# Gate weights of a perceiver layer's FFN in eight loads of 2 MB instead of sixteen of 1 MB

## The chip, the cores and the metric

One Trainium2 chip; the program runs on all 8 of its cores, with no exchange between them. The time is that of the slowest core, in microseconds (us). Each core has its own engines: TensorE (PE, with its weight load PEld), VectorE (DVE), ScalarE (ACT), GpSimd (POOL) and SyncE (SP), which here does nothing but start DMAs. MB is 1024 KB here where a load's size is meant.

## The reference

One layer on x of 4 x 128 x 1024, all in float32. Core n computes half (64) of the rows of batch n // 2.

```
x = x + xattn(layernorm(x))   # keys and values: 2048 rows of ctx, the last 128 replaced by projections of x
x = x + lattn(layernorm(x))   # 16 heads of linear attention with decay, q, k, v and out projections 1024x1024
x = x + ffn(layernorm(x))

def weight_quant(w):
    s = 1.0 / clip(mean(abs(w)), 1e-5, None)
    return clip(round(w * s), -1.0, 1.0) / s

def ffn(x):                   # w_gate, w_up: 4096x1024, w_down: 1024x4096
    h = silu(bit_linear(x, w_gate)) * bit_linear(x, w_up)
    return bit_linear(rms_norm(h, ln_weight), w_down)
```

`bit_linear` rounds its weights with `weight_quant`. No weight can be rounded before the mean of the absolute values of its whole matrix is known, so each of the three FFN matrices (16 MB) is read, summed, and only then rounded.

## The kernel before

**Units.** All big operands come in by DMAs that SP issues. An "a" unit is 128 rows of 1024 float32, so 512 KB in rows of 4 KB; it goes into a slot of a ring. a0 to a7 are the weights of the cross attention's q (UQ), a8 to a11 and a16 to a19 those of k (UK), a24 to a27 and a32 to a35 those of v (UV), all from `wx`; a12 to a15, a20 to a23, a28 to a31 and a36 to a38 are the context (UC, from `ctx`); a39 to a70 are the linear attention's weights (from `wl`). An "f" unit is 128 rows of 2048 float32, 1 MB in rows of 8 KB, and has its own room in SBUF: f0 to f15 are the gate matrix, f16 to f31 up, f32 to f47 down. Such a room is kept until the unit has been summed, rounded (`w16`) and made ternary (`tern`), all in place.

**SP's order.** `dma_order()` makes one list: the a units in the order LOADS, and ahead of the n-th of them each f unit whose number in GATE_BEFORE (UP_BEFORE, DOWN_BEFORE) is n. SP goes through the list. Ahead of an a unit it waits until PE has used the unit that held the slot before (`unit_used`, L337). A gate unit waits for nothing, apart from f14 and f15, which wait for the first eight uses.

```
GATE_BEFORE = [1, 6, 12, 13, 13, 16, 20, 21, 22, 23, 24, 26, 28, 28, 28, 28]
```

**The cross attention** goes over four blocks of 512 keys. PE first projects q (a0 to a7, L871). For block b it multiplies scores (`scores(b)`, L916), projects four units of k or v (L871), and then, in `block_values(b)`, transposes the probabilities (L923, once ACT has made their exponential, L473) and, for each of four context units, transposes the unit of the next block (L891) and multiplies the unit of this one into the values (L938), which frees its slot. DVE takes the block's scores to a running maximum (`negmax`, L679), on which the exponential waits.

**The gate weights beside it.** Units 1, 4, 5, 6, 7, 9, 10, 14 and 15 are summed on DVE (L579), the others on ACT (L415), each at a point that a table names: DVE sums f1, f4, f5, f6, f7 and f9 after the keys of block 0 (ahead of block 1's maximum), and f10, f14 and f15 ahead of block 2's. DVE adds up all sixteen (`tot`, L589), does block 2's maximum, and PE spreads the mean over the partitions with a product of `ones` and `tot` (L949), which stands after the first two v units, a24 and a25. DVE then makes `wscale` (L596), and from there ACT (L426) and DVE (L609, L613) round the gate weights, which frees rooms for the up weights, and so on to the end.

**Waits.** Each gate unit has its own semaphore, `ffn_landed[f]`, on which `wait_ffn` waits.

Of the kernel before, what the change touches and what calls it, by code (L numbers as in the profile page):

```python
# [10 lines left out]
F32 = mybir.dt.float32  # L11
# [7 lines left out]
P = 128  # L19
# [47 lines left out]
NG = 16  # L67
GATE, UP, DOWN = 0, NG, 2 * NG
NF = 3 * NG
# [23 lines left out]
def dma_order():  # L93

    places = list(zip(GATE_BEFORE + UP_BEFORE + DOWN_BEFORE, range(NF)))
    order = []
    for n in range(UNITS + 1):
        order += [("f", f) for b, f in places if b == n]
        order += [("a", k) for k in LOADS[n:n + 1]]
    return order  # L100


ORDER = dma_order()
MASK_AFTER = LOADS.index(UC[3])

# [6 lines left out]
    return f % NG not in SUMMED_ON_DVE[f // NG]  # L112


def build(nc, x_in, mask, ctx, wx, bqk, bv, wl, wf, lnw_in, rmsw, rot_in, decay, ident_in, swap_in, out):
    es = ExitStack()
    with es:
        base = (nc.sbuf_base + 31) // 32 * 32

        def at(name, kib, shape, dt):  # L120
            return nc.alloc_sbuf_tensor_at(name, shape, dt, offset=base + int(kib * KIB))
# [5 lines left out]
        def f_room(f):  # L127
            m, n = divmod(f, NG)
            return (range(0, 8 * NG, 8), UP_ROOMS, DOWN_ROOMS)[m][n]

        raw = [at(f"ffn_raw{f}", f_room(f), [P, 2048], F32) for f in range(NF)]
        w16 = [at(f"w16_{f}", f_room(f), [P, 2, 2048], I16)[:, :, 0:1024] for f in range(NF)]
        tern = [at(f"tern{f}", f_room(f - f % 4) + (2, 6, 0, 4)[f % 4], [P, 2, 1024], FP8) for f in range(DOWN)]
        tern += [at(f"tern{f}", f_room(f), [P, 2, 2048], BF16)[:, :, 0:1024] for f in range(DOWN, NF)]
# [81 lines left out]
        def sem(name):  # L216
            return es.enter_context(nc.semaphore(name))
# [13 lines left out]
        ffn_landed = [sem(f"ffn_landed{s}") for s in range(NG)]  # L231
# [79 lines left out]
            eng.wait_ge(ring_landed[SLOT[k]], 16 * TURN[k])  # L311

        def wait_ffn(eng, f):
            eng.wait_ge(ffn_landed[f % NG], 16 * (f // NG + 1))

        def acts_upto(r):
            return sum(rounds_on_act(n) for n in range(r + 1))
# [4 lines left out]
        @block.sync  # L322
        def _(sp):
            sp.dma_start(x[:], x_in).then_inc(x_landed, 16)

            def source(k):
                for first, units in enumerate((UQ, UK, UV)):
                    if k in units:
                        return wx[EB * first + units.index(k)]
                return ctx[UC.index(k)] if k < ULK else wl[k - ULK]  # L330

            for kind, n in ORDER:
                if kind == "a":
                    if LAST[n] is not None:

                        sp.wait_ge(unit_used, LAST[n] + 1)
                    sp.dma_start(ring[SLOT[n]][:], source(n)).then_inc(ring_landed[SLOT[n]], 16)  # L337
                else:
                    m, u = divmod(n, NG)
                    if m == 0 and 8 * u >= 112:  # L340

                        sp.wait_ge(unit_used, EB)
                    elif m == 1 and u < 12:

                        sp.wait_ge(ternary, FREED[u] + 1)
                    elif m == 1 and u < 14:

                        sp.wait_ge(scores_done, KB)
                    elif m == 1:

                        sp.wait_ge(pv_done, 1)
                    elif m == 2 and u < 12:

                        sp.wait_ge(ternary, UP + FREED[u] + 1)
                    elif m == 2 and u < 13:

                        sp.wait_ge(o_done, 1)
                    elif m == 2 and u < 15:

                        sp.wait_ge(unit_used, UNITS)  # L360
                    elif m == 2:

                        sp.wait_ge(gate_done, 1)
                    sp.dma_start(raw[n][:], wf[n]).then_inc(ffn_landed[n % NG], 16)
                if (kind, n) == ("a", LOADS[MASK_AFTER]):
                    for b in range(2):
                        sp.dma_start(sc[:, b, :], mask[:, 512 * b:512 * b + 512]).then_inc(mask_landed[b], 16)

            sp.wait_ge(y_done, 1)
            for h in range(2):  # L370
                sp.dma_start(out[:, 512 * h:512 * h + 512],
                             xd[OWN * h:OWN * h + OWN, :]).then_inc(out_landed, 16)
            sp.wait_ge(out_landed, 32)
# [24 lines left out]
        def _(act):  # L398
# [9 lines left out]
            def sum_abs(upto):  # L408

                for f in range(done["abs"], upto):  # L410
                    if sums_on_act(f):
                        wait_ffn(act, f)
                        done["sums"] += 1
                        junk_free(abs_act, done["sums"])
                        nc.scalar.activation(junk[:], raw[f][:], ACT.Abs, accum_out=absacc[:, f:f + 1],  # L415
                                             saturate=False).then_inc(abs_act, 1)
                done["abs"] = max(done["abs"], upto)
# [147 lines left out]
        def _(dve):  # L565
# [9 lines left out]
            def sum_abs(upto):  # L575
                for f in range(done["abs"], upto):
                    if not sums_on_act(f):
                        wait_ffn(dve, f)
                        nc.vector.tensor_reduce(absacc[:, f:f + 1], raw[f][:], AX.X, ALU.add,  # L579
                                                apply_absolute_value=True).then_inc(abs_dve, 1)  # L580
                done["abs"] = max(done["abs"], upto)
# [610 lines left out]
```

## Time and profile before

| | |
|---|---|
| time, median of 2 runs | 339.49 us (338.7 to 340.28) |
| time of the profiled execution | 335.98 us |
| its slowest core (core 2), first to last instruction | 333.9 us |
| its eight cores | 324.9 to 333.9 us |
| mean granted TensorE clock of core 2 | 0.833 of full speed |
| DMA | 90.37 MB, mean 271 GB/s on core 2 |
| what SP loads in f units | 48 of 1024.0 KB, median 16.0 us from issue to landing |

All rows below are of core 2 of the profiled execution. Times in them are us from the start of its span. In rows of the timeline stand start, duration, engine, line, operation, output<-input, count, and in brackets how long the engine had been idle and what ended that; several instructions in a row with nothing between them are merged into one row.

### The profile page before, as it was taken

What the parts mean: (1) busy time and instruction counts of PE and PEld (TensorE: products, weight loads), DVE (VectorE), ACT (ScalarE), POOL (GpSimd) and SP (SyncE); (2) the same over time, 40 slices, a digit from 0 to 9 for tenths busy, and PEclk for the clock granted to TensorE, in tenths of its full rate; (3) what the DMA queues carried; (4) which work ended last, traced back from release to release, by engine and by line L of the source; (5) the groups of instructions that cost most, each with busy time, mean ns of one, the idle gap of its engine ahead of it and who ended that gap; (6) DMA issues with size and microseconds to landing.
All of it is one profiled execution on the core that took longest, in us unless ns stands there. A gap on an engine that the chain in (4) does not pass through costs nothing.

```text
span 333.2 us, 2371 instructions; the slowest of 8 cores (324.9 to 333.9 us)
## 1 busy us (share of the span) xinstructions
PE 242.5 (73%) x842; PEld 111.3 (33%) x842; DVE 184.0 (55%) x225; ACT 142.1 (43%) x149; POOL 4.4 (1%) x16
## 2 busy tenths in 40 slices
PE   0799859995869496997384967696976697923575
PEld 0545414641335153542132422132461133503121
DVE  2201211394615727499826966999520127896993
ACT  1101630200218147492100993992037242674992
POOL 1000000000000000000000000000000010000000
PEclk9999998999899898799587879797787756985557
DMA  7999999999999758999999998999999999920001
GB/s 207 306 334 282 326 343 322 313 340 330 325 236 336 254 191 250 273 313 329 329 328 328 319 323 288 255 304 324 330 316 328 350 332 331 347 76 1 0 0 31
DMA packets 18909, 90.37 MB, mean 271 GB/s; under 512 B 2377, under 2 KB 2761, under 8 KB 12754
## 3 DMA queue, kind: packets, MB, share of 16 engines
q1 hardware_dynamic: 17728, 88.87, 82.1%
q10 hardware_dynamic: 1170, 1.36, 1.8%
q8 instruction: 6, 0.10, 0.1%
q14 instruction: 5, 0.04, 0.0%
HBM read 89.96 MB, written 0.26 MB: 271 GB/s over the span
## 4 chain that ended last, share of the span: by engine, by line
PE 39%; DMA 32%; DVE 18%; issue 5%; ACT 3%; SPq 1%; ACTq 1%; POOL 0%; POOLq 0%; DVEq 0%
DMA ring<-wx 13%; PE ps L871 12%; DMA ring<-wl 12%; DMA ring<-ctx 8%; PE ps L938 6%; DVE tern L613 5%; PE ps L916 4%; DVE w L609 4%; PE ps L891 3%; PE ps L880 3%; PE ps L1073 3%; PE ps L1054 2%; DVE absacc L579 2%; PE ps L1107 2%; ACT w L426 1%
## 5 line engine op out<-in xcount | busy, mean ns | idle before, releaser
L871 PE MATMUL ps<-ring,xT 128*128 128x512 f32 x160 | 85.1, 684 | 22.4 <-DMA ring<-wx 13.8
L426 ACT ACTIVATE w<-ffn_raw,wscale 128x2048 int16<-128x2048 f32 x32 | 61.1, 1994 | 17.8 <-DVE wscale L596 17.8
L579 DVE TENSOR_REDUCE absacc<-ffn_raw 128x1 f32<-128x2048 f32 x23 | 51.4, 2278 | 14.1 <-DMA ffn_raw<-wf 14.0
L871 PEld LDWEIGHTS ps<-ring,xT 128*128 128x128 f32 x160 | 33.7, 219 | 71.7 <-issue 42.9
L415 ACT ACTIVATE junk<-ffn_raw 128x2048 fp8e4<-128x2048 f32 x25 | 47.8, 1910 | 16.4 <-DMA ffn_raw<-wf 15.0
L613 DVE TENSOR_SCALAR tern<-w 128x2048 fp8e4<-128x2048 int16 (+1 forms) x48 | 48.4, 1045 | 2.7 <-ACT w L426 1.6
L938 PE MATMUL ps<-ring,pT 128*128 128x512 f32 x60 | 31.5, 658 | 0.8 <-DVE pT L690 0.8
L916 PE MATMUL ps<-keysT,qT 128*128 128x512 f32 x64 | 28.2, 593 | 0.9 <-DVE keysT L652 0.9
L891 PE MATMUL ps<-ident,ring 128*128 128x128 f32 x120 | 17.4, 295 | 7.6 <-DMA ring<-ctx 3.6
L443 ACT COPY keysT<-ps 128x512 f32<-128x512 f32 x15 | 8.8, 587 | 33.0 <-PE ps L891 32.9
L652 DVE COPY keysT<-ps 128x512 f32<-128x512 f32 x15 | 10.3, 690 | 20.9 <-PE ps L891 20.9
L609 DVE TENSOR_SCALAR w<-ffn_raw,wscale 128x2048 int16<-128x2048 f32 x16 | 20.5, 1280 | 0.0
L1107 PE MATMUL ps<-tern,hqT 128*64 128x512 bf16 x64 | 15.0, 632 | 6.8 <-DVE tern L613 6.8
L891 PEld LDWEIGHTS ps<-ident,ring 128*128 128x128 f32 x120 | 14.9, 152 | 14.1 <-issue 8.2
L916 PEld LDWEIGHTS ps<-keysT,qT 128*128 128x128 f32 x64 | 12.1, 190 | 15.9 <-issue 15.8
L1073 PE MATMUL ps<-tern,xqT 128*64 128x512 fp8e4 x128 | 15.7, 411 | 0.7 <-ACT xqT L535 0.7
L473 ACT ACTIVATE sc<-sc,negmax 128x512 f32<-128x512 f32 x4 | 2.9, 714 | 30.8 <-DVE negmax L679 30.8
L938 PEld LDWEIGHTS ps<-ring,pT 128*128 128x128 f32 x60 | 11.6, 211 | 11.1 <-issue 9.7
L860 PE MATMUL ps<-ident,stage 128*128 128x128 f32 x16 | 3.9, 424 | 14.0 <-DVE stage L634 14.0
L880 PE MATMUL ps<-ring,oT 128*64 128x512 f32 x32 | 10.7, 814 | 4.6 <-DMA ring<-wl 3.9
L880 PE MATMUL ps<-ring,xT 128*64 128x512 f32 x32 | 9.8, 711 | 3.4 <-DMA ring<-wl 3.3
L690 DVE COPY pT<-ps 128x512 f32<-128x512 f32 x4 | 2.8, 692 | 16.7 <-PE ps L923 16.7
(140 smaller groups left out, 157.3 us busy)
## 6 DMA issues: line engine op xcount, KB each, us to landing
ffn_raw<-wf SPq DMA_DIRECT2D x48, 1024.0 KB, 16.1
ring<-wl SPq DMA_DIRECT2D x32, 512.0 KB, 7.7
ring<-wx SPq DMA_DIRECT2D x24, 512.0 KB, 15.5
ring<-ctx SPq DMA_DIRECT2D x15, 512.0 KB, 11.2
x<-x_in SPq DMA_DIRECT2D x1, 512.0 KB, 4.9
sc<-mask SPq DMA_DIRECT2D x2, 256.0 KB, 13.5
sc<-mask ACTq DMA_DIRECT2D x2, 256.0 KB, 11.9
asb<-decay ACTq DMA_DIRECT2D x1, 512.0 KB, 9.9
```

The costliest lines, as they stand in the source:

```text
L415: nc.scalar.activation(junk[:], raw[f][:], ACT.Abs, accum_out=absacc[:, f:f + 1], saturate=False).then_inc(abs_act, 1)
L426: nc.scalar.activation(w16[r], raw[r][:].rearrange("p (h c) -> p h c", h=2), ACT.Copy, scale=wscale[:, m:m + 1]).then_inc(round_act, 1)
L579: nc.vector.tensor_reduce(absacc[:, f:f + 1], raw[f][:], AX.X, ALU.add, apply_absolute_value=True).then_inc(abs_dve, 1)
L609: link(nc.vector.tensor_scalar(w16[r], raw[r][:].rearrange("p (h c) -> p h c", h=2), scale, 1.0, ALU.mult, ALU.min))
L613: nc.vector.tensor_scalar(tern[r][:, :, :], w16[r], -1.0, 1.0, ALU.max, ALU.min, **clamp).then_inc(ternary, 1)
L871: ins = nc.tensor.matmul(ps[:, b + h, :], lhs[:, c, :], ring[SLOT[units[c]]][:, 512 * h:512 * h + 512], start=(c == 0), stop=(stop and c = ...
L880: ins = nc.tensor.matmul(ps[OWN * h:OWN * h + OWN, b, :], lhs[:, c, 0:OWN], ring[SLOT[units[c]]][:, 512 * h:512 * h + 512], start=(c == 0) ...
L891: ins = nc.tensor.transpose(ps[:, b + c // 4, (c % 4) * P:(c % 4 + 1) * P], src[:, c * P:(c + 1) * P], ident[:])
L916: ins = nc.tensor.matmul(ps[:, 6, :], qT[:, c, :], keysT[:, c, :], start=(c == 0), stop=(c == EB - 1))
L938: ins = nc.tensor.matmul(ps[:, 2 + h, :], pT[:, c, :], values[:, 512 * h:512 * h + 512], start=(c == 0), stop=(c == BT - 1))
L1073: ins = nc.tensor.matmul(ps[OWN * t:OWN * t + OWN, b, :], xqT[:, c, :], tern[f][:, c % 2, 512 * t:512 * t + 512], start=(c == 0), stop=(c ...
L1107: ins = nc.tensor.matmul(ps[OWN * h:OWN * h + OWN, 2, :], hqT[:, j, OWN * t:OWN * t + OWN], tern[f][:, ib % 2, 512 * h:512 * h + 512], sta ...
```

## The change

The eight pairs of gate units become eight loads of 2 MB: the host lays the two units of a pair side by side, so that a partition's row is 16 KB, and a load fills two neighbouring rooms. The even unit's semaphore stands for both; `raw` of a gate unit is a half of the pair's tensor. In SP's list the load stands at the place of the even unit. Up and down weights, all arithmetic and the order on the other engines stay.

```diff
     for n in range(UNITS + 1):
-        order += [("f", f) for b, f in places if b == n]
+        order += [("f", f) for b, f in places if b == n and (f >= UP or f % 2 == 0)]
         order += [("a", k) for k in LOADS[n:n + 1]]
...
-        raw = [at(f"ffn_raw{f}", f_room(f), [P, 2048], F32) for f in range(NF)]
+        raw_pair = [at(f"ffn_pair{f}", f_room(f), [P, 4096], F32) for f in range(0, NG, 2)]
+        raw = [raw_pair[f // 2][:, 2048 * (f % 2):2048 * (f % 2) + 2048] for f in range(NG)]
+        raw += [at(f"ffn_raw{f}", f_room(f), [P, 2048], F32) for f in range(NG, NF)]
...
         def wait_ffn(eng, f):
-            eng.wait_ge(ffn_landed[f % NG], 16 * (f // NG + 1))
+            if f < UP:
+                eng.wait_ge(ffn_landed[f - f % 2], 16)
+            else:
+                eng.wait_ge(ffn_landed[f % NG], 16 * (f // NG + 1 - f % 2))
...
-                    sp.dma_start(raw[n][:], wf[n]).then_inc(ffn_landed[n % NG], 16)
+                    if m == 0:
+                        sp.dma_start(raw_pair[n // 2][:], wg[n // 2]).then_inc(ffn_landed[n], 16)
+                    else:
+                        sp.dma_start(raw[n][:], wf[n - UP]).then_inc(ffn_landed[n % NG], 16)
```

f1, f3, f5, f7, f9 and f11 move ahead of the a units that stood between them and their partner; f13 and f15 stood behind theirs already. On SP, at the start of the program (the first rows of its order; the `wx` loads into ring_194 to ring_201 are a0 to a7, ffn_raw_49 and _50 are f0 and f1), before:

```order
L337 DMA ring_193<-ctx 128x1024
L364 DMA ffn_raw_49<-wf 128x2048
L337 DMA ring_194<-wx 128x1024
L337 DMA ring_195<-wx 128x1024
L337 DMA ring_196<-wx 128x1024
L337 DMA ring_197<-wx 128x1024
L337 DMA ring_198<-wx 128x1024
L364 DMA ffn_raw_50<-wf 128x2048
L337 DMA ring_199<-wx 128x1024
```

and now (f0 with f1 is ffn_pair_49, a0 to a7 go to ring_186 to ring_193):

```order
L342 DMA ring_185<-ctx 128x1024
L370 DMA ffn_pair_49<-wg 128x4096
L342 DMA ring_186<-wx 128x1024
L342 DMA ring_187<-wx 128x1024
L342 DMA ring_188<-wx 128x1024
L342 DMA ring_189<-wx 128x1024
L342 DMA ring_190<-wx 128x1024
L342 DMA ring_191<-wx 128x1024
```

The load of 1 MB that stood between a4 and a5 is now part of the one ahead of a0. On SP, in the stretch in which PE multiplies the values of block 0, before (ffn_raw_55 to _60 are f6 to f11; the four `wx` loads are a16 to a19, the four `ctx` loads a28 to a31):

```order
L364 DMA ffn_raw_55<-wf 128x2048
L337 DMA ring_193<-wx 128x1024
L364 DMA ffn_raw_56<-wf 128x2048
L337 DMA ring_194<-wx 128x1024
L364 DMA ffn_raw_57<-wf 128x2048
L337 DMA ring_195<-wx 128x1024
L364 DMA ffn_raw_58<-wf 128x2048
L337 DMA ring_196<-wx 128x1024
L364 DMA ffn_raw_59<-wf 128x2048
L337 DMA ring_193<-ctx 128x1024
L337 DMA ring_194<-ctx 128x1024
L364 DMA ffn_raw_60<-wf 128x2048
```

and now (ffn_pair_52 is f6 with f7, _53 f8 with f9, _54 f10 with f11):

```order
L370 DMA ffn_pair_52<-wg 128x4096
L342 DMA ring_185<-wx 128x1024
L342 DMA ring_186<-wx 128x1024
L370 DMA ffn_pair_53<-wg 128x4096
L342 DMA ring_187<-wx 128x1024
L342 DMA ring_188<-wx 128x1024
L370 DMA ffn_pair_54<-wg 128x4096
L342 DMA ring_185<-ctx 128x1024
L342 DMA ring_186<-ctx 128x1024
```

f9 no longer has a18 ahead of it, and f11 has passed a28 and a29. Between these two places f3 stands ahead of a8 and f5 ahead of a9, a10 and a11.

## Rows read from the trace of the kernel before

**Rows 1.** Timeline, start to block 0's values: PE, PE's weight load, ACT.

```profile
15.76 16.80 PE L871 MATMUL ps<-ring,xT 128*128 128x512 f32 x32 [0.79 <-DMA ring<-wx]
...
26.93 0.30 PEld L871 LDWEIGHTS ps<-ring,xT 128*128 128x128 f32 x2 [0.57 <-DMA ring<-wx]
...
46.67 1.91 ACT L415 ACTIVATE junk<-ffn_raw 128x2048 fp8e4<-128x2048 f32 x1 [2.74 <-DMA ffn_raw<-wf]
...
51.05 7.42 PE L871 MATMUL ps<-ring,xT 128*128 128x512 f32 x12 [5.11 <-DMA ring<-wx]
```

**Rows 2.** Stretches: us; busy of PE, PEld, DVE, ACT, POOL; clock; DMA share; GB/s.

```profile
51.00:58.00 7.00, 6.95 (x12) 3.11 (x13) 0.00 (x0) 0.00 (x0) 0.00 (x0) 0.71 0.85 277
...
104.00:114.00 10.00, 5.23 (x13) 2.00 (x11) 5.31 (x3) 4.83 (x6) 0.00 (x0) 0.96 0.99 354
114.00:118.00 4.00, 3.49 (x4) 1.50 (x5) 2.93 (x6) 0.00 (x0) 0.00 (x0) 0.50 0.71 283
116.00:126.00 10.00, 10.00 (x30) 4.97 (x29) 2.16 (x8) 3.44 (x6) 0.00 (x0) 0.80 0.44 153
134.00:190.00 56.00, 42.07 (x98) 19.19 (x97) 39.17 (x46) 21.25 (x22) 0.75 (x2) 0.76 0.99 333
```

**Rows 3.** Two ring loads issued on a short queue (a21, a36), issue to landing.

```profile
L337 SPq DMA_DIRECT2D ring<-ctx x1: 327/327/327, 54.9 to 54.9; - x1
DMA to landing us min/median/max: 5.1/5.1/5.1
...
L337 SPq DMA_DIRECT2D ring<-ctx x1: 328/328/328, 118.3 to 118.3; - x1
DMA to landing us min/median/max: 3.6/3.6/3.6
```

**Rows 4.** Timeline, block 0's sums on DVE to block 1's values.

```profile
68.38 11.04 DVE L579 TENSOR_REDUCE absacc<-ffn_raw 128x1 f32<-128x2048 f32 x5
...
83.49 2.29 DVE L579 TENSOR_REDUCE absacc<-ffn_raw 128x1 f32<-128x2048 f32 x1 [4.07 <-DMA ffn_raw<-wf]
84.78 2.78 PE L871 MATMUL ps<-ring,xT 128*128 128x512 f32 x4 [2.93 <-DMA ring<-wx]
...
90.42 1.91 PE L891 MATMUL ps<-ident,ring 128*128 128x128 f32 x8
```

**Rows 5.** The load of a28, the first key unit of block 2.

```profile
L337 SPq DMA_DIRECT2D ring<-ctx x1: 328/328/328, 78.1 to 78.1; - x1
DMA to landing us min/median/max: 11.6/11.6/11.6
```

**Rows 6.** Timeline, scores of block 2 to the gate weights' scale.

```profile
102.20 7.03 PE L916 MATMUL ps<-keysT,qT 128*128 128x512 f32 x16
...
110.06 2.29 DVE L579 TENSOR_REDUCE absacc<-ffn_raw 128x1 f32<-128x2048 f32 x1 [4.19 <-DMA ffn_raw<-wf]
112.85 2.29 DVE L579 TENSOR_REDUCE absacc<-ffn_raw 128x1 f32<-128x2048 f32 x1 [0.50 <-DMA ffn_raw<-wf]
114.51 6.38 PE L871 MATMUL ps<-ring,xT 128*128 128x512 f32 x8 [5.29 <-DMA ring<-wx]
...
116.99 0.15 DVE L679 TENSOR_SCALAR negmax<-kmax 128x1 f32<-128x1 f32 x1
...
120.72 0.28 PE L949 MATMUL ps<-tot,ones 128*128 128x1 f32 x2
...
121.23 0.16 DVE L596 RECIPROCAL wscale<-wmean 128x1 f32<-128x1 f32 x1
```

**Rows 7.** The load of a27, the third behind a24, issue to landing.

```profile
L337 SPq DMA_DIRECT2D ring<-wx x1: 327/327/327, 102.4 to 102.4; - x1
DMA to landing us min/median/max: 15.7/15.7/15.7
```

More of the change, by code:

```diff
@@ L112, in sums_on_act, with build @@
     return f % NG not in SUMMED_ON_DVE[f // NG]
-def build(nc, x_in, mask, ctx, wx, bqk, bv, wl, wf, lnw_in, rmsw, rot_in, decay, ident_in, swap_in, out):
+def build(nc, x_in, mask, ctx, wx, bqk, bv, wl, wg, wf, lnw_in, rmsw, rot_in, decay, ident_in, swap_in, out):
     es = ExitStack()
@@ L1161 @@
         "wl": np.concatenate([rows(a[f"L0_attn_W{n}"]) for n in "kqvo"]),
-        "wf": np.concatenate([hidden_units(a["L0_ffn_w_gate"]), hidden_units(a["L0_ffn_w_up"]), down]),
+        "wg": hidden_units(a["L0_ffn_w_gate"]).reshape(NG // 2, 2, P, 2048).transpose(0, 2, 1, 3).reshape(NG // 2, P, 4096),
+        "wf": np.concatenate([hidden_units(a["L0_ffn_w_up"]), down]),
         "lnw_in": np.stack([a["L0_ffn_ln_weight"].reshape(2 * IC, 512), _spread()], axis=1),
@@ L1168 @@
     shared = {k: np.ascontiguousarray(v, dtype=np.float32) for k, v in shared.items()}
-    names = ["x_in", "mask", "ctx", "wx", "bqk", "bv", "wl", "wf", "lnw_in", "rmsw", "rot_in", "decay",
+    names = ["x_in", "mask", "ctx", "wx", "bqk", "bv", "wl", "wg", "wf", "lnw_in", "rmsw", "rot_in", "decay",
              "ident_in", "swap_in"]
```

## The prediction, made before the changed kernel was run

> **What bounds the kernel now.** The first view to read is the table of stretches [rows 2]. The DMA engines are nearly always busy (share 0.99 in 104 to 114 us and again from 134 to 190 us), at 333 to 354 GB/s, while PE works about half to three quarters of that time. In two places they are not: 51 to 58 us (0.85) and above all 116 to 126 us (0.44). There PE is the one that works all the time, and SP has nothing to issue, because a ring slot comes free only when PE has used what is in it. So two things take turns: the stream of loads, and the chain of PE, DVE and ACT that frees slots and rooms.
>
> The second view is the timeline, for the waits that end in a landing. They give the arrivals: a0 at 15.76 us, a5 at 26.93, f3 at 46.67, a9 at 51.05 [rows 1], f9 at 83.49 and a19 at 84.78 [rows 4], f14 at 110.06, f15 at 112.85 and a24 at 114.51 [rows 6]. a28 was issued at 78.1 us and landed 11.6 us later, at 89.7 [rows 5].
>
> The third thing to find is the knot through which everything passes: the product that spreads the gate weights' mean (PE, 120.72 us) and the scale behind it (121.23) [rows 6]. From it come the rounding of the gate weights, on DVE and ACT, the rooms for the up weights, block 2's exponential (it stands behind a rounding on ACT) and, through the freed slots, all later loads. I find no slack behind it: the DMA share goes to 0.99 soon after [rows 2], and the start of that stretch hangs on it too. So I ask what the change does to the instant of 120.72 us. It waits for three things: PE must have done a24 and a25, DVE must have added f14 and f15, and DVE must have block 2's maximum, which was there at 117.14. PE was last, by 3.6 us, and PE had waited 5.29 us for a24 to land.
>
> **Part 1, larger rows and fewer loads.** The same bytes are read. Does a load of 2 MB move them faster? In the run of f13, f14, f15 a load of 1 MB lands every 2.8 us (110.06, 112.85) with rows of 8 KB. Right behind it three loads of 512 KB in rows of 4 KB, a25 to a27, took from 114.5 to 118.1 (102.4 + 15.7, [rows 7]), 1.2 us each, so 2.4 us for a MB. Half the row and twice the number of loads cost nothing there. If anything the smaller ones were faster, by 0.4 us for a MB. Each of the loads has a long way from issue to landing, but lies queued behind others, so a fixed part of it is hidden. I take 0 for the sixteen MB and keep as ends the step from 4 to 8 KB repeated, in either direction: some 0.3 us x 16 = 4.5 us slower or faster.
>
> SP issues eight DMAs fewer, about 0.3 us each [rows 3], but SP's issues lie ahead of the transfers by many us. 0.
>
> At the same place the Trainium skill (DMA: Bandwidth & Descriptors, Anatomy of one DMA, and Bandwidth) would have a fixed cost of about 2.0 us in each DMA and advises large ones. Charged in full to each of the eight loads saved, an estimate by that page is 16 us less. The landings 2.8 us apart speak against charging it at all. In the opposite sense, the same skill (HBM Reference, Specifications) puts a core's share at about 358 GB/s when both cores of a pair stream. The 354 GB/s of 104 to 114 us agrees with that, and then the size of the row can bring nothing in such a stretch.
>
> **Part 2, the start.** f1 is now ahead of a0. From a0 to a5 five units of 0.5 MB and f1 landed, 3.5 MB in 26.93 - 15.76 = 11.2 us, 3.2 us for a MB. So a0 lands at 19.0. a7's place in the stream is unchanged, but PE can't catch up: it needed 16.8 us for the eight units and waited little (0.57 us for a5). Of the 3.2 us it saves perhaps 0.3, and q is done 2.9 us later. The next place waits for a load anyway: PE idled 5.11 us until a9 landed [rows 1], so these 2.9 us would be covered. But a9 moves as well: f5 is now ahead of it, 1 MB more. It lands 3.1 us later, at 54.2, and PE is through a11 and ready for block 0's values at 61.4 instead of 58.3.
>
> **Part 3, what the delay does to the stream.** A slot is freed 3 us later: a21's issue goes from 54.9 to 57.9. Before, f5 was still in the queue then, as cover. Now only a10, a11 and a20 are, through about 59. a21 landed 5.1 us after its issue, and a36, on an empty queue, 3.6 [rows 3]; so a21 lands between 61.5 and 63.0, where a full queue would bring it at 60.6. Against this the old stream lost time here too: share 0.85 over 7 us is 1.0 us [rows 2]. f6 and f7, which follow at once and together, fill the queue again. I take 0.6 us of lost streaming net, with 0 and 3.1 as ends (all of the delay kept).
>
> Up to a19 the same bytes have then been read as before. So a19 lands at 84.8 + 0.6 = 85.4.
>
> **Part 4, DVE's sums and block 1.** DVE starts its six sums 3.1 us later, at 71.5, and five take 11.04: to 82.5. The sixth waited 4.07 us for f9. f9 has lost a18 ahead of it, 1.6 us, so it lands at 83.5 + 0.6 - 1.6 = 82.5. The wait is gone, and the sums end at 84.8 instead of 85.8 [rows 4]. So the 3.1 us are absorbed here, and block 1's maximum comes 1 us earlier.
>
> What is late next is a28. It needed to be there at 90.42 and landed at 89.7, just in time. Now f11 is ahead of it: 89.7 + 0.6 + 3.2 = 93.5. PE's transposes for block 2, and all behind them, move by 3.1 us: block 2's scores end at 112.3 instead of 109.2 [rows 4 to 6]. The cover is PE's 5.29 us of idling ahead of a24. Of it 3.1 are used. The slots of a24 to a27 are freed 3 us later too, but f12 to f15, 4 MB, lie ahead of them in the queue.
>
> **Part 5, the knot.** a24's bytes are in the same place as before, so it lands at 114.5 + 0.6 = 115.1. PE's eight matmuls on a24 and a25 took 6.38 us, at a granted clock of 0.50, after the pause; block 2's scores before it took 7.03 us for 16 [rows 2, 6]. The same again gives 121.3 for the mean's product. DVE: f14 and f15 now land together, at 112.85 + 0.6 = 113.5. Before, f14's sum was done when f15 came. Now both follow: 2 x 2.29 = 4.6, to 118.0, and from there to the maximum it took 117.14 - 115.14 = 2.0, so 120.0. That is 2.9 us later than before, and still hidden, by 1.3 us. On ACT the pair f12 and f13 is summed later in the same way; ACT then waited for the scale, so that costs nothing.
>
> If PE's pause, now 2.8 us instead of 5.3, leaves it at full clock, its eight matmuls take 3.5 us, and DVE decides: 120.1, that is 0.6 earlier than before.
>
> **The sum:** start 0 (covered by the waits for a9 and f9), lost streaming +0.6, row size 0, f14 with f15 0 (hidden), a28 0 (hidden). The knot moves from 120.7 to 121.3. The profiled execution took 335.98 us (span 333.9 and 2.1 around it), which becomes 336.6. The median of the runs shown is 3.5 us above the profiled one; on its scale the forecast is 339.5 + 0.6 = 340.1 us, and I give 340.
>
> **The rivals.** *The delay is kept* (slower). If the queue runs dry around 58 to 62 us for longer, the whole 3.1 us of the start reach a19 and a24: 342.6. For it: a21's issue hangs on PE's work at half clock. Against it: f6 and f7 come at once behind. It decides as soon as a24 lands more than 0.3 us later than before; beyond that each us costs one.
>
> *Rows of 16 KB run more slowly.* Each 0.1 us for a MB on the sixteen costs 1.6 us; by the step seen from 4 to 8 KB it is 4.5 us: 344. The change would be over 2% slower from 0.42 us for a MB. Against it: the smaller step compares two neighbouring stretches only, and nothing in the rows ties it to the row's size.
>
> *Each load has a cost of its own that shows.* Then eight fewer loads help: by 0.3 us for a MB it is 4.5 us, 335. Against it: a25 to a27, which came at 1.2 us each. (The fixed cost of the Trainium skill's page named in part 1 would be the far end of this case.)
>
> *The row is cut up again*, so that the DMA engines see packets of 8 KB as before. Then only the order has changed, and all steps but part 1 hold: 340 as well.
>
> **How the numbers follow.** Forecast (within about 2 us of 340) 0.59, cut-up rows with the same time 0.07, delay kept 0.14, slower rows 0.10, cheaper loads 0.10. The first three and half of each of the last two lie within 2%, which is about what a measurement of this kernel can tell from no change. Over 2% faster needs 332.7, over 2% slower 346.3: 0.05 each. Range: from the lower bound of part 1, 335.0, to its upper one, 344.5. It leaves out some 0.05 to 0.08 on each side.
>
> **What would show it.** In the changed kernel's trace: a0 at 19.0 us and a9 at 54.2; no idling of DVE ahead of f9; PE idle ahead of the transposes for block 2 until 93.5; f14 and f15 summed back to back; a24 at 115.1, and the mean's product at 121.3. The number of packets tells whether a row of 16 KB is one. The forecast is wrong if a24 moves by more than 2 us, if DVE and not PE is last at the mean's product by more than 1 us, or if slack behind the knot gives the shift back.

## The result, and the profile after

| | before | after |
|---|---|---|
| time, median | 338.97 us (42 runs) | 340.30 us (43 runs) |
| ratio, 95% interval | | 1.0066 [1.0045, 1.0088], so +2.2 us |
| profiled execution | 335.98 us | 342.34 us |
| spans of its cores | 324.9 to 333.9 us | 323.9 to 339.4 us |
| mean span of its eight cores | 330.9 us | 332.1 us |

Some executions are slow ones, in which the cores of one die show a lower granted clock than the others; all ratios leave them out while the medians do not, and the profiles of e4 and e5, which were such executions, are not used.

The forecast was 340 us, 0.6 above the kernel before; by the ratio the measured change is 2.2 (the two medians, over all runs, differ by 1.3). The two profiled executions differ by more than the two kernels, so the single rows below are read for what waits for what, and sizes are taken from means over cores and from the ratios.

The rows of PE's ring work on the slowest core (core 7) answer to [rows 1, 4]:

```profile
19.35 15.50 PE L879 MATMUL ps<-ring,xT 128*128 128x512 f32 x32 [4.14 <-DMA ring<-wx]
...
54.49 8.11 PE L879 MATMUL ps<-ring,xT 128*128 128x512 f32 x12 [5.64 <-DMA ring<-wx]
...
72.51 11.05 DVE L587 TENSOR_REDUCE absacc<-ffn_pair 128x1 f32<-128x2048 f32 x5
...
88.09 2.29 DVE L587 TENSOR_REDUCE absacc<-ffn_pair 128x1 f32<-128x2048 f32 x1 [4.52 <-DMA ffn_pair<-wg]
89.98 5.72 PE L879 MATMUL ps<-ring,xT 128*128 128x512 f32 x8 [6.09 <-DMA ring<-wx]
...
99.69 1.09 PE L899 MATMUL ps<-ident,ring 128*128 128x128 f32 x8 [3.55 <-DMA ring<-ctx]
```

a0 was ready at 19.35 us (forecast 19.0) and a9 at 54.49 (forecast 54.2). So far it went as forecast. Then DVE still waited 4.52 us for f9, where no wait was forecast, and a18 and a19 were late too (the row at 89.98). PE's transposes for block 2 waited for a28 until 99.69 us, where 93.5 was forecast. What happened between is in the stretches of the same core, with columns as in [rows 2]:

```profile
51.00:58.00 7.00, 3.50 (x4) 1.51 (x5) 0.00 (x0) 0.00 (x0) 0.00 (x0) 0.65 0.67 242
58.00:66.00 8.00, 8.00 (x29) 4.26 (x28) 1.38 (x2) 0.59 (x1) 0.00 (x0) 0.88 0.55 142
66.00:84.00 18.00, 17.89 (x59) 8.83 (x57) 13.04 (x8) 1.76 (x3) 0.00 (x0) 1.00 1.00 307
```

and the second of them in the kernel before (its first is in [rows 2]):

```profile
58.00:66.00 8.00, 8.00 (x41) 5.07 (x40) 2.77 (x4) 1.76 (x3) 0.00 (x0) 1.00 0.96 280
```

From 51 to 66 us the DMA engines lost 0.33 x 7 + 0.45 x 8 = 5.9 us of streaming, where before they lost 0.15 x 7 + 0.04 x 8 = 1.4. SP's own rows (start, time until the last issue) show why:

```profile
48.89 14.08 SPq L342 DMA_DIRECT2D ring<-ctx  x4
63.01 0.43 SPq L370 DMA_DIRECT2D ffn_pair<-wg  x1
```

a20 was issued at 48.9 us and a21 to a23 only as PE freed their slots, the last at 62.6. f6 with f7 stands behind them and waits for nothing of its own, but SP goes through its list in order, so it was issued at 63.0 (58.9 before). With f5 already read (it landed at 53.0 us) and a20 in at 59.1, nothing but the one or two units just issued was in the queue.

The end of the gate sums on the same core answers to [rows 6]:

```profile
111.80 7.03 PE L924 MATMUL ps<-keysT,qT 128*128 128x512 f32 x16
...
120.23 4.48 DVE L587 TENSOR_REDUCE absacc<-ffn_pair 128x1 f32<-128x2048 f32 x2 [4.75 <-DMA ffn_pair<-wg]
122.26 6.63 PE L879 MATMUL ps<-ring,xT 128*128 128x512 f32 x8 [3.43 <-DMA ring<-wx]
124.81 0.17 DVE L597 TENSOR_REDUCE tot<-absacc 128x1 f32<-128x16 f32 x1
126.56 0.15 DVE L687 TENSOR_SCALAR negmax<-kmax 128x1 f32<-128x1 f32 x1
...
128.73 0.28 PE L957 MATMUL ps<-tot,ones 128*128 128x1 f32 x2
```

f14 and f15 are summed back to back, and PE is last at the mean's product, by 2.0 us. On core 6 of the same execution, whose span is 12 us shorter, it is the other way round:

```profile
112.03 4.48 DVE L587 TENSOR_REDUCE absacc<-ffn_pair 128x1 f32<-128x2048 f32 x2 [1.16 <-DMA ffn_pair<-wg]
...
114.06 3.60 PE L879 MATMUL ps<-ring,xT 128*128 128x512 f32 x8
116.62 0.17 DVE L597 TENSOR_REDUCE tot<-absacc 128x1 f32<-128x16 f32 x1
118.36 0.15 DVE L687 TENSOR_SCALAR negmax<-kmax 128x1 f32<-128x1 f32 x1
...
118.57 0.38 PE L957 MATMUL ps<-tot,ones 128*128 128x1 f32 x2 [0.92 <-DVE negmax L687]
```

Here PE came to a24 without a pause, took 3.60 us at a granted clock of 1.00 (112 to 118 us) for what takes 6.63 on core 7 (0.56 from 122 to 129 us), and waited 0.92 us for DVE. The cores differ in when a24 lands: at 113.7 us on core 6 and at 122.1 on core 7, two cores that were 1.8 us apart in the profile before (114.5 and 112.7).

The packets fell from 18909 in the profile before to 17757, which is 144 for each of the eight loads saved: 128 for its rows and 16 others. So a row of 16 KB is one packet.

Means over the eight cores of one profiled execution each, from the landings and the ends in the traces (us; "PE behind DVE" is the time from the end of block 2's maximum to the mean's product):

| | a0 | a9 | a23 | a19 | a28 | scores 2 end | a24 | PE behind DVE | product |
|---|---|---|---|---|---|---|---|---|---|
| before | 15.1 | 49.9 | 64.0 | 84.0 | 89.0 | 109.1 | 113.3 | 2.8 | 118.9 |
| after | 18.6 | 54.1 | 68.3 | 88.9 | 96.6 | 115.3 | 117.2 | 0.5 | 122.7 |
| e1, order alone | 18.1 | 52.4 | 64.5 | 85.0 | 93.3 | 113.3 | 114.4 | 1.7 | 118.8 |
| e2, pairs, rows of 8 KB | 18.2 | 52.8 | 66.0 | 86.5 | 94.3 | 114.7 | 115.2 | 0.2 | 120.4 |
| e3, after again | 18.0 | 52.9 | 65.8 | 86.7 | 94.4 | 114.6 | 114.6 | 0.1 | 119.9 |
| e6, order without f1 | 14.5 | 52.7 | 66.7 | 86.6 | 95.0 | 115.2 | 116.3 | 1.9 | 121.0 |
| e7, late pairs | 14.8 | 49.3 | 62.5 | 82.2 | 87.0 | 107.5 | 110.5 | 0.6 | 116.1 |
| e8, f15 behind a24 | 14.7 | 49.2 | 62.4 | 82.6 | 87.6 | 108.1 | 108.2 | 0.2 | 116.0 |
| e9, f5 only | 14.9 | 52.2 | 65.8 | 85.7 | 90.7 | 111.7 | 114.3 | 2.2 | 119.5 |
| e10, f7, f9, f11 | 14.9 | 49.0 | 62.1 | 82.1 | 89.9 | 111.3 | 110.7 | 1.7 | 115.7 |
| e11, pairs at odd | 10.7 | 46.4 | 61.2 | 84.6 | 86.3 | 109.8 | 113.2 | 1.0 | 119.1 |
| e12, pairs placed | 10.7 | 46.8 | 65.6 | 84.8 | 92.6 | 112.7 | 113.5 | 0.3 | 119.0 |

Another execution of the same program may move such a mean by up to 3 us: compare after with e3, the same program, whose product stands 2.8 us earlier. The profile before is also the latest of those that share its order up to a19: there e7 and e8 have 82.2 and 82.6 us, 1.4 to 1.8 earlier.

### The profile page after: what moved, and what is told of

Its sections match the earlier page's. It is cut to its first block, busy times and chain, and to the rows that moved or that the text cites. A ratio compares the mean times of both kernels' runs of the same rounds, so it can differ in the third digit from the quotient of the medians.

```text
span 339.4 us, 2363 instructions; the slowest of 8 cores (323.9 to 339.4 us)
## 1 busy us (share of the span) xinstructions
PE 242.2 (71%) x842; PEld 112.3 (33%) x842; DVE 183.8 (54%) x225; ACT 142.3 (42%) x149; POOL 4.4 (1%) x16
## 2 busy tenths in 40 slices
DMA packets 17757, 90.37 MB, mean 266 GB/s; under 512 B 2249, under 2 KB 2633, under 8 KB 12626
## 4 chain that ended last, share of the span: by engine, by line
PE 39%; DMA 33%; DVE 13%; ACT 7%; issue 4%; ACTq 1%; SPq 0%; POOL 0%; POOLq 0%; DVEq 0%
DMA ring<-wx 18%; PE ps L879 16%; DMA ring<-wl 10%; PE ps L946 7%; ACT w L434 6%; DMA ring<-ctx 5%; DVE tern L621 3%; PE ps L888 3%; PE ps L1081 3%; PE ps L899 2%; PE ps L924 2%; PE ps L1062 2%; DVE w L617 2%; DVE absacc L587 2%; PE ps L1031 1%
## 5 line engine op out<-in xcount | busy, mean ns | idle before, releaser
L879 PE MATMUL ps<-ring,xT 128*128 128x512 f32 x160 | 86.2, 696 | 27.5 <-DMA ring<-wx 19.6
L434 ACT ACTIVATE w<-ffn_raw,wscale 128x2048 int16<-128x2048 f32 x21 | 40.0, 1989 | 5.9 <-DVE wscale L604 5.9
L423 ACT ACTIVATE junk<-ffn_raw 128x2048 fp8e4<-128x2048 f32 x18 | 34.4, 1910 | 10.0 <-DMA ffn_raw<-wf 8.8
L946 PE MATMUL ps<-ring,pT 128*128 128x512 f32 x60 | 33.9, 702 | 0.8 <-DVE pT L698 0.8
L587 DVE TENSOR_REDUCE absacc<-ffn_raw 128x1 f32<-128x2048 f32 x14 | 31.2, 2277 | 1.8 <-DMA ffn_raw<-wf 1.8
L434 ACT ACTIVATE w<-ffn_pair,wscale 128x2048 int16<-128x2048 f32 x11 | 21.1, 2003 | 10.8 <-DVE wscale L604 10.8
L587 DVE TENSOR_REDUCE absacc<-ffn_pair 128x1 f32<-128x2048 f32 x9 | 20.1, 2279 | 9.3 <-DMA ffn_pair<-wg 9.3
L1115 PE MATMUL ps<-tern,hqT 128*64 128x512 bf16 x64 | 12.2, 496 | 8.7 <-DVE tern L621 8.7
L423 ACT ACTIVATE junk<-ffn_pair 128x2048 fp8e4<-128x2048 f32 x7 | 13.4, 1911 | 5.2 <-DMA ffn_pair<-wg 4.8
L617 DVE TENSOR_SCALAR w<-ffn_raw,wscale 128x2048 int16<-128x2048 f32 x11 | 14.1, 1281 | 0.0
## 6 DMA issues: line engine op xcount, KB each, us to landing
ring<-wx SPq DMA_DIRECT2D x24, 512.0 KB, 18.1
sc<-mask ACTq DMA_DIRECT2D x2, 256.0 KB, 14.5
```

Of the source, the lines that this page charges most:

```text
L434: nc.scalar.activation(w16[r], raw[r][:].rearrange("p (h c) -> p h c", h=2), ACT.Copy, scale=wscale[:, m:m + 1]).then_inc(round_act, 1)
L617: link(nc.vector.tensor_scalar(w16[r], raw[r][:].rearrange("p (h c) -> p h c", h=2), scale, 1.0, ALU.mult, ALU.min))
L879: ins = nc.tensor.matmul(ps[:, b + h, :], lhs[:, c, :], ring[SLOT[units[c]]][:, 512 * h:512 * h + 512], start=(c == 0), stop=(stop and c = ...
L946: ins = nc.tensor.matmul(ps[:, 2 + h, :], pT[:, c, :], values[:, 512 * h:512 * h + 512], start=(c == 0), stop=(c == BT - 1))
L1115: ins = nc.tensor.matmul(ps[OWN * h:OWN * h + OWN, 2, :], hqT[:, j, OWN * t:OWN * t + OWN], tern[f][:, ib % 2, 512 * h:512 * h + 512], sta ...
```

## The experiments

Four series, each with its own runs of the kernel before on the same chip: e1 to e4, e5 to e8 (the same chip), e9 to e11, e12. Medians are over all runs. A diff below shows the lines that matter; of a change of GATE_BEFORE from e6 on, the new line alone.

| run | median us | before, same series | ratio, 95% |
|---|---|---|---|
| e1 order alone | 338.02 | 335.30 | 1.0158 [1.0061, 1.0255] |
| e2 pairs, rows of 8 KB | 340.03 | 335.30 | 1.0193 [1.0096, 1.0289] |
| e3 after again | 338.05 | 335.30 | 1.0159 [1.0070, 1.0247] |
| e4 rows of 4 KB | 338.52 | 335.30 | 1.0147 [1.0036, 1.0259] |
| e5 before again | 334.89 | 335.61 | 0.9958 [0.9925, 0.9992] |
| e6 order without f1 | 338.09 | 335.61 | 1.0054 [1.0021, 1.0086] |
| e7 late pairs | 334.87 | 335.61 | 0.9965 [0.9929, 1.0001] |
| e8 f15 behind a24 | 334.70 | 335.61 | 0.9944 [0.9902, 0.9986] |
| e9 f5 only | 338.01 | 335.24 | 1.0089 [1.0042, 1.0137] |
| e10 f7, f9, f11 | 333.90 | 335.24 | 0.9969 [0.9927, 1.0010] |
| e11 pairs at odd | 335.86 | 335.24 | 1.0053 [1.0012, 1.0094] |
| e12 pairs placed | 336.55 | 335.86 | 1.0007 [0.9962, 1.0052] |

The four ratios of the first series rest on three to five runs of each kernel and share a base of four, whose mean is 332.6 us; the 24 comparable runs of the kernel before in the next series, on the same chip, have 335.7. So all four may be too high by as much as 0.9%. Against those 24 runs the means of e1, e2, e3 and e4 are 0.4, 1.0, 0.6 and 0.5% slower.

**e1: the order alone.** Sixteen loads of 1 MB again, in the changed kernel's order.

```diff
-GATE_BEFORE = [1, 6, 12, 13, 13, 16, 20, 21, 22, 23, 24, 26, 28, 28, 28, 28]
+GATE_BEFORE = [1, 1, 12, 12, 13, 13, 20, 20, 22, 22, 24, 24, 28, 28, 28, 28]
```

> Sixteen gate loads of 1 MB in rows of 8 KB, each with its own semaphore, as before, but in the order of the changed kernel: f1 ahead of a0, f3 of a8, f5 of a9, f7 of a16, f9 of a18, f11 of a28. Theory O (the order costs the time: a late start of q, a28 late, f9 and the streaming lost around 60 us): ratio to before 1.005 to 1.009, that is +1.7 to +3 us, as the changed kernel itself, and a9 at 54 us. Theory R (rows of 16 KB cost the time): no more than the +0.6 us of the forecast, ratio 0.999 to 1.003, with a9 late all the same. Theory W (the wait for both units of a pair costs it): as R.

It is slower than before (by more than the 1.005 to 1.009 expected, but see the base above), and within 0.1 us of the changed kernel in the same series (338.02 and 338.05). So neither the row of 16 KB nor the load of 2 MB nor the wait for both units of a pair (theory W) is needed for the loss.

**e2: pairs with rows of 8 KB.** From the changed kernel.

```diff
-                        sp.dma_start(raw_pair[n // 2][:], wg[n // 2]).then_inc(ffn_landed[n], 16)
+                        sp.dma_start(raw_pair[n // 2][:].rearrange("p (t c) -> p t c", t=2),
+                                     wg[n // 2].rearrange("t p c -> p t c")).then_inc(ffn_landed[n], 16)
```

> The changed kernel's eight loads of 2 MB, its order and its semaphores, but each row of 16 KB of a partition is read as two rows of 8 KB from two places in HBM. Theory O and theory W: as the changed kernel, ratio to before 1.005 to 1.009. Theory R: 0.999 to 1.003, and the ten MB from f6 to f15 land faster than in the changed kernel's trace, where they are late on five of the eight cores.

Its packets are 18781, 128 for each pair more than after, so the rows were cut. That gave nothing back: 340.03 against 338.05 for e3. Theory R falls with e1 and e2 as the cause of the loss.

**e3: the changed kernel again.**

> The changed kernel as it is, on the same chip as its parts. All theories: ratio to before 1.004 to 1.009. Theory R adds that f15 lands 3 to 4 us later than before in the mean over the cores; theory O adds about 1 us, and scatter between the two cores of a pair for the rest.

The ratio is higher than in the comparison of 43 runs, and above what was expected; its interval overlaps that one's. a24 lands at 114.6 in the mean, and DVE is last at the mean's product on seven of the eight cores.

**e4: gate rows of 4 KB.** The kernel before, with the source of a gate unit laid out as two blocks.

```diff
-                    sp.dma_start(raw[n][:], wf[n]).then_inc(ffn_landed[n % NG], 16)
+                    if m == 0:
+                        sp.dma_start(raw[n][:].rearrange("p (t c) -> p t c", t=2),
+                                     wg[n].rearrange("t p c -> p t c")).then_inc(ffn_landed[n], 16)
+                    else:
+                        sp.dma_start(raw[n][:], wf[n - UP]).then_inc(ffn_landed[n % NG], 16)
```

> The kernel before, with its order and its sixteen gate loads of 1 MB, but each row of 8 KB is read as two rows of 4 KB. It asks for the price of the row's size from the other side. If larger rows are slower (theory R, by the step seen between two neighbouring stretches, some 0.3 us for a MB), this gains up to 4 us: ratio 0.988 to 0.997. Theories O and W: nothing, 0.998 to 1.002. If smaller rows cost a fixed time each: slower, above 1.002.

It did not gain, as theory R wanted: 1.0147, on the side of a cost for smaller rows. But the ratio rests on three runs of e4 (335.11, 338.57 and 338.71 us) and on the low base above, and against the next series it is 1.005. So a loss from half the row is possible and not shown. It was not pursued.

**e5: the kernel before against itself.**

> The kernel before against itself. What it differs by is the error of such a comparison. Any theory: ratio 1.000, and its interval should hold it; in the series of the first four runs the kernel before stood 1.4 to 1.9% below every other kernel, which may be such an error.

0.9958, and its interval does not hold 1.000, although it should. So such a ratio can be off by 0.4%, and 0.994 to 0.997 in this table is no gain. By the medians e6 stands 3.2 us above e5 and 2.5 above the series' runs of before.

**e6: the order, but f1 in its old place.**

```diff
+GATE_BEFORE = [1, 6, 12, 12, 13, 13, 20, 20, 22, 22, 24, 24, 28, 28, 28, 28]
```

> The order of the changed kernel with sixteen loads of 1 MB, as in e1, but f1 stays where it was, between a4 and a5, so that q starts as before (a0 at 14 to 16 us). Theory A (the late start is what is carried to the end): no difference from before, ratio 0.998 to 1.002. Theory B (a28 and a29 behind f11, with a9 behind f5): the larger part of e1's difference stays, 1.003 to 1.008, and block 2's scores end 2 to 4 us late, near a24's landing.

a0 is back at 14.5 us, and the loss is still there. Theory A falls: the loss doesn't need the late start of q. Nor is a cost of it seen: a9, for which PE waits anyway, lands at 52.7 here and at 52.4 in e1, and the two medians are 338.09 and 338.02 us. Theory B names two causes, the places of f5 and of f11; e9 and e10 take them apart.

**e7: late pairs.** Only f12 with f13 and f14 with f15 are 2 MB, in rows of 16 KB; their neighbours in the order are as before.

```diff
+        raw_pair = {f: at(f"ffn_pair{f}", f_room(f), [P, 4096], F32) for f in (12, 14)}
...
+                    if n in raw_pair:
+                        sp.dma_start(raw_pair[n][:], wg[(n - 12) // 2]).then_inc(ffn_landed[n], 16)
+                    else:
+                        sp.dma_start(raw[n][:], wf[n]).then_inc(ffn_landed[n % NG], 16)
```

> Only f12 with f13 and f14 with f15 are loads of 2 MB with rows of 16 KB; they stood side by side before, so the order is that of before. Theory R (rows of 16 KB slow the stream, 0.3 us for a MB or more): the stretch from a31 to f15 takes 1 us or more longer than before, and the time rises by as much, 1.003 or more. Theory W (f14 and f15 landing together move DVE's sum and the maximum by 2.3 us, hidden behind PE by about 1 us): 1.000 where PE is last at the mean's product, up to +1 us where DVE is. Theory O: 1.000.

No loss, and theory R's sign is absent: from a31's landing to f15's, the 4 MB of the two pairs, it takes 12.2 us in the mean and 12.9 in the profile before. DVE's maximum comes closer to PE (0.6 us in the mean, 2.8 before), so the joint landing costs 2.2 us on DVE, where part 5 said 2.9, and stays hidden when nothing else moves.

**e8: f15 behind a24.** One number of the kernel before.

```diff
+GATE_BEFORE = [1, 6, 12, 13, 13, 16, 20, 21, 22, 23, 24, 26, 28, 28, 28, 29]
```

> The kernel before with one number changed: f15 is loaded behind a24 and not ahead of it. Outside both kernels compared so far, to test that the mean's product is the knot: a24 lands 3 us earlier (about 111), f15 1.5 us later (114.4), DVE's maximum comes at 118.7 and PE, with a25 in at about 115.6, is through at 117.5 to 119. If the knot is what carries the time, the product stands 1.5 to 2 us earlier and the time falls by as much, ratio 0.994 to 0.996. If something behind the knot decides (the stream of loads after 134 us), the product comes earlier and the time stays, 1.000.

On its slowest core the maximum is the last thing at the product, at 118.4 us:

```profile
114.04 2.29 DVE L579 TENSOR_REDUCE absacc<-ffn_raw 128x1 f32<-128x2048 f32 x1 [2.36 <-DMA ffn_raw<-wf]
...
118.18 0.15 DVE L679 TENSOR_SCALAR negmax<-kmax 128x1 f32<-128x1 f32 x1
118.39 0.58 PE L949 MATMUL ps<-tot,ones 128*128 128x1 f32 x2 [0.42 <-DVE negmax L679]
```

In the mean the product stands at 116.0 us, but e7, of the same series, has it at 116.1 with f15 ahead of a24. The median, 334.70 us, is 0.2 us below that of e5, the kernel before itself. A gain of 1.5 to 2 us is therefore not shown, nor is it excluded by 12 runs. Whether a shift of the product alone comes through to the end stays open.

**e9: f5 ahead of a9, nothing else.**

```diff
+GATE_BEFORE = [1, 6, 12, 13, 13, 13, 20, 21, 22, 23, 24, 26, 28, 28, 28, 28]
```

> The kernel before with one load moved: f5, 1 MB, stands ahead of a9, a10 and a11 and not behind them. Theory K (the delay is kept: a9's 3 us come back at every slot that is freed, and a23, a19, f15 and a24 follow): in the profile a9, a23, a19 and a24 all land 3 to 4 us late, and the time rises by 2 to 3 us, ratio 1.005 to 1.010. Theory L (the forecast's: the stream catches up, 0.6 us are lost): a9 late by 3, a19 and a24 by less than 1, ratio 0.999 to 1.003.

The time rises by 2.8 us, within what theory K said and outside theory L's. Against the profile before, which is a late one, a9 lands 2.3 us later in the mean, a23 and a19 1.7 and a24 1.0, less than K's 3 to 4. The better measure is e10, on the same chip, which leaves a9's place as before and has the same bytes ahead of a23, a19 and a24: against it the four are 3.2, 3.7, 3.6 and 3.7 us late. So theory K holds. Core 4, the slowest, shows PE's wait for a9 until 52.08 us and the lost streaming:

```profile
52.08 7.90 PE L871 MATMUL ps<-ring,xT 128*128 128x512 f32 x12 [5.28 <-DMA ring<-wx]
```

```profile
51.00:58.00 7.00, 5.92 (x9) 2.59 (x10) 0.00 (x0) 0.00 (x0) 0.00 (x0) 0.66 0.59 194
58.00:66.00 8.00, 8.00 (x35) 4.78 (x34) 2.08 (x3) 1.17 (x2) 0.00 (x0) 0.92 0.72 212
```

One load of 1 MB, moved by three places, costs about as much as the whole change (1.0089 [1.0042, 1.0137] and 1.0066 [1.0045, 1.0088]).

**e10: f7, f9 and f11 ahead, f1, f3 and f5 as before.**

```diff
+GATE_BEFORE = [1, 6, 12, 13, 13, 16, 20, 20, 22, 22, 24, 24, 28, 28, 28, 28]
```

> The kernel before with f7 ahead of a16, f9 ahead of a18 and f11 ahead of a28; f1, f3 and f5 stay. Theory K: a9 and a23 as before, a28 lands 3 us late, block 2's scores end up to 3 us late but still ahead of a24; a24 and the time as before, ratio 0.998 to 1.002. Theory M (a28's delay is what is carried): ratio 1.005 or more, with a24 late.

No loss. Block 2's scores end 2.2 us later in the mean than in the profile before, 0.6 us behind a24's landing, so that the cover is used up; but the time is that of the kernel before. Theory M falls; the stream is full in the critical stretch (core 3):

```profile
51.00:58.00 7.00, 6.75 (x17) 2.81 (x15) 0.23 (x1) 0.00 (x0) 0.00 (x0) 0.83 0.83 274
58.00:66.00 8.00, 8.00 (x38) 4.98 (x39) 2.54 (x4) 1.76 (x3) 0.00 (x0) 1.00 0.99 286
```

**e11: each pair at its odd unit's place.** The changed kernel's loads of 2 MB, later instead of earlier.

```diff
+GATE_BEFORE = [6, 6, 13, 13, 16, 16, 21, 21, 23, 23, 26, 26, 28, 28, 28, 28]
```

> The changed kernel's eight loads of 2 MB, each at the place of its odd unit, so that a0, a8 to a11, a16 and a28 come earlier than before and not later. Theory K, which says that the time hangs on when the ring units land and free their slots: a9 lands at about 46 us and not 49 to 51, a23 3 us earlier, a24 1 to 3 us earlier, the time 1 to 3 us below the kernel before, ratio 0.991 to 0.998. Theory L, or the row size as the cause: no gain, 0.999 or more.

The expected gain did not come. a9 and a23 were 3 us earlier, as wanted, and a19 was not. f6 with f7 now stood behind a16, whose slot PE frees only with block 0's first values, so SP issued nothing from 54 to 63 us, and the queue ran dry (core 1):

```profile
49.81 4.53 SPq L342 DMA_DIRECT2D ring<-ctx  x3
63.02 0.33 SPq L342 DMA_DIRECT2D ring<-wx  x1
63.38 0.43 SPq L370 DMA_DIRECT2D ffn_pair<-wg  x1
```

```profile
58.00:66.00 8.00, 7.51 (x30) 4.67 (x31) 1.39 (x2) 1.17 (x2) 0.00 (x0) 0.79 0.30 111
```

So theory K needs a second half: early ring units help only if SP has something to issue while PE works them off.

**e12: the pairs, placed for that.**

```diff
+GATE_BEFORE = [6, 6, 13, 13, 17, 17, 20, 20, 22, 22, 24, 24, 28, 28, 28, 28]
```

> The changed kernel's eight loads of 2 MB, placed for the ring: f0 with f1 ahead of a5, f2 with f3 ahead of a9, f4 with f5 behind a20, f6 with f7 straight behind a23 as in the changed kernel and not behind a16's wait as in e11, f8 with f9 ahead of a18, f10 with f11 ahead of a28. Theory K (the instants at which the ring units land and free their slots, and whether SP then has something to issue, carry the time): a9 at 46 us, a23 at 61 to 63, the stream doesn't run dry at 62 us as in e11, a19 1 to 3 us earlier than in the kernel before, ratio 0.991 to 0.998. Theory R (the size of row or load costs by itself): no gain, 1.003 or more, like e11.

The stream doesn't run dry (core 1), and the loss is gone: 1.0007 with all sixteen units in loads of 2 MB.

```profile
51.00:58.00 7.00, 6.89 (x23) 3.40 (x21) 1.39 (x2) 0.68 (x2) 0.00 (x0) 0.81 0.92 277
58.00:66.00 8.00, 4.88 (x17) 2.87 (x18) 0.69 (x1) 0.59 (x1) 0.00 (x0) 0.70 1.04 297
```

A gain was expected, and none came: in the mean a23 lands at 65.6, where 61 to 63 was expected, and a19 at 84.8, no earlier than before. By the interval a loss of up to 0.5%, 1.7 us, isn't excluded. No version here is shown to beat the kernel before.

**The runs together.** Streaming lost between 51 and 66 us, from the two shares (us, on the slowest core and in the mean of all eight); beside it the ratio, and by how much the mean span of the eight cores, over the comparable runs of both, is longer than that of the kernel before in the same series (in the first, against the low base of four):

| run | lost, slowest | lost, mean | ratio | mean span, us |
|---|---|---|---|---|
| after | 5.9 | 5.3 | 1.0066 | |
| e6 | 6.0 | 5.0 | 1.0054 | +3.3 |
| e9 | 5.1 | 5.0 | 1.0089 | +4.0 |
| e3 | 6.8 | 4.9 | 1.0159 | +4.0 |
| e11 | 6.0 | 4.4 | 1.0053 | +1.5 |
| e2 | 5.6 | 4.1 | 1.0193 | +5.1 |
| e1 | 4.4 | 3.3 | 1.0158 | +3.2 |
| before | 1.4 | 1.4 | | |
| e8 | 2.5 | 1.2 | 0.9944 | -0.8 |
| e7 | 2.8 | 0.9 | 0.9965 | +0.3 |
| e10 | 1.3 | 0.7 | 0.9969 | -0.4 |
| e12 | 0.2 | 0.3 | 1.0007 | +0.8 |

All that lost the streaming are slower, all that kept it are not, whatever the size of the loads. The size of the loss and the size of the slowdown don't follow each other that closely. e4 stands outside this table, as its profile isn't used.

## Why the prediction came out as it did

The time lies in its range and on the forecast side; the change, 2.2 us, is 1.6 above the sum's 0.6. That 340.3 stands so close to 340 is luck: the base of the forecast, 339.5, was a median of two runs, where 42 give 339.0, and the sum was not right in its terms. Of the signs of a wrong forecast that I had named, two came: a24 moved by 3.9 us in the mean, where 2 was the limit, and on core 0 PE waited 1.47 us for DVE at the mean's product, where 1 was.

**Row size and number of loads: 0.** Right, for 8 to 16 KB and within what the runs can tell: e1 and e3 agree, and take 14.6 and 14.5 us from a31's landing to f15's, 4 MB in rows of 8 and of 16 KB; e7 shows no loss, and e12 has every gate load at 2 MB for the time of before, to 0.5%. The rival of rows that are cut up again falls by the packets: a row of 16 KB is one. The end "4.5 us slower" was not met, nor was "cheaper loads". The ends themselves were mis-sized: the step that I had read is 0.4 us for a MB, which is 6.4 us for sixteen and not 4.5, so the range should have been wider. A fixed cost charged in full to each load saved would have shown in e12 as time won; its ratio is 1.0007. The Trainium skill (DMA: Bandwidth & Descriptors, Anatomy of one DMA) puts that cost at about 2.0 us for DMAs that GpSimd issues, where these are issued by SP; the estimate from it, 16 us, does not show here. The neighbouring stretches from which I took the step said that the smaller row is no dearer; the three runs of e4 lean the other way. That reading was weak.

**The start.** About right: a0 was late by 3.5 us in the mean, where 3.2 was forecast, and a9 by 4.2, where it was 3.1. e6 shows the same loss without a0's part.

**Lost streaming: 0.6 us.** This is the step that failed, and it is a term of the wrong size. The shares of the slowest cores give 5.9 us after against 1.4 before, so 4.5 more (3.8 in the mean of all cores), and a19 lands 4.9 us later in the mean, where I had written 0.6. I gave a21 the right landing (61.5 to 63.0; on core 7 it landed 3.5 us after its issue at 58.3) and then counted the queue as full again. But a22 and a23 hang on PE in the same way (on core 7 they were issued at 60.9 and 62.6), and f6 with f7 stands behind them in SP's list: a21 took 3.5 us and a22 3.6 us from issue to landing, each 0.5 MB, with next to nothing else in the queue. This is the rival *the delay is kept*, to which I gave 0.14, as far as a24: 3.9 us late in the mean, beyond even the 3.1 that was the upper end of the term. e9 shows it with one load moved. It changes two things at once, though: a9 and with it the freed slots are later, and f5 no longer fills the gap. e11 shows that the empty gap alone is enough; no run has the first without the second.

**DVE's sums.** Wrong with it: f9 landed late, and the wait stayed on seven of the eight cores, 4.52 us on core 7.

**a28 behind f11.** Right in that it is hidden: e10 has it and loses nothing. In the changed kernel the cover is nearly used up, though: block 2's scores end 6.2 us later in the mean, where 3.1 was forecast, and 1.9 us ahead of a24's landing, 4.2 before.

**The knot.** I had two branches and took PE as the last, at 121.3. Both occur. On four of the eight cores (0, 2, 5, 6) a24 lands by 115.8 us, PE pauses for less than 1 us or not at all and takes a24 and a25 in 3.60 to 3.87 us, and then waits 0.80 to 1.47 us for DVE's maximum. On the other four a24 lands at 119.6 us or later, PE pauses for 3.3 us or more, takes 5.37 to 6.63 us, and is last. The product moves from 118.9 to 122.7 in the mean, 3.8 us. So the rise of 0.6 us at this point was wrong too.

**What gives part of it back.** The product is 3.8 us late and the time 2.2. I had said there was no slack behind the knot, and by these numbers there may be 1 to 2 us of it: from the product to the last instruction the eight cores take 212.0 us in the mean in the profile before, 209.4 after and 209.0 in e3. But e7 and e8, whose product isn't late, take 210.3 and 210.0, e6, whose product is, 211.8, and the product itself differs by 2.8 us between after and e3. No run here tells slack from scatter; this stays open. If there is slack, two terms were wrong in opposite directions: too small a loss at the stream, and nothing given back behind.

## What to carry to other kernels

When a queue of loads is issued in order and some of them wait for slots, ask for each place what is still in the queue while the issuer is stopped. A load that waits for nothing is cover for those stops, and what it is worth depends on where it stands: moving 1 MB by three places cost 0.9% here (e9), while all sixteen MB in larger loads, placed with an eye to the stops, cost nothing that could be measured (e12). Pulling such a load forward, here by merging it with its partner, does two things: the units that it passes arrive later, and the gap that it used to fill is empty. The second alone was enough for a loss (e11).

## What was not expected of the hardware

Double the row (16 KB for 8 KB) on the sixteen MB of gate weights changed nothing that can be measured (e1 338.02 us, e3 338.05). Half of it, 4 KB, may have cost something, 1.47% [0.36, 2.59] by three runs against a low base, and isn't settled. The same program on the same chip, compared as two kernels, gave 0.9958 with an interval that ends at 0.9992. And two cores of one execution can stand far apart: 327.2 and 339.4 us on cores 6 and 7 of the changed kernel, with a24 landing 8.4 us apart.
